# A small attention layer and a mixture of experts on one core: the first batch's entry, one row load and the first two experts are reordered

### What is the reference?

```python
def reference(x, w_attn, w_proj, router, gate, up, down):     # x: 8 x 512 x 256, 16 heads of 16
    q, k, v = split(layernorm(x) @ w_attn)
    att = softmax(where(causal, q @ k.T * 0.25, -inf))         # for each batch and head
    x = x + (att @ v) @ w_proj
    xf = layernorm(x).reshape(4096, 256)
    topw, topi = top_k(softmax(xf @ router), 8); topw /= topw.sum()   # 64 experts
    # each expert takes its tokens in order of position, at most CAP of them (the kernel: 128 rows of an expert)
    h = silu(xe @ gate[e]) * (xe @ up[e])                      # 96 hidden units
    out[token] += (h @ down[e]) * weight
    return x + out
```

### Which lines change?

Four things are changed. (1) For batch 0: x is requested first and the weights after it on SyncE's queue (before: on ScalarE's); a tiny activation comes first on ScalarE, so its function table is loaded then; qk jobs 2 and 3 and both v jobs write to PSUM banks of their own; SyncE stores each part as soon as it is there instead of waiting for the third; the stacks of the first half are loaded in two groups of four heads, K by SyncE and Q by ScalarE, and the scores of the first two pairs of heads wait for the first group only; SyncE stores the second half's parts after the second group has landed. (2) The clears of the Ks rows write float32 words, half as many elements. (3) The x rows of batch 7 are requested ahead of the second dozen of expert weights instead of behind it. (4) Experts 0 and 1 are projected, joined and weighed in their own turn, experts from 2 on as before.

```diff
@@ -69,6 +70,7 @@
 RANK_0 = 2
 PW = 1280
 KB_OF_PART = ((0, 3), (1, 2))
+TWO_ONES = struct.unpack("<f", struct.pack("<I", 0x3F803F80))[0]
 WRING = 24
 WROW = 4 * I + C
 
@@ -178,6 +180,8 @@
         s_passed = sem("passed")
         s_pick = sem("pick_ready")
         s_spread = sem("spread_filled")
+        s_table = sem("activation_table_in")
+        s_first = sem("first_heads_in")
         s_zero = sem("zeros_ready")
         s_const = sem("consts_ready")
         s_id0 = sem("const_fill")
@@ -295,6 +299,15 @@
 
         BANK = {(name, k): n % 2 for n, (_, _, name, k, _) in enumerate(JOBS)}
 
+        FIRST_BANK = {("qk", 2): 2, ("qk", 3): 3, ("v", 0): 4, ("v", 1): 5}
+
+        def bank_of(name, k, b):
+
+            n = BANK.get((name, k), 0)
+            return FIRST_BANK.get((name, k), n) if isinstance(b, int) and b == 0 else n
+
+        banks = ps_jobs + ps_max[0:2] + ps_exp
+
         def there(rep, off):
             return 0 <= rep + off < B
 
@@ -314,10 +327,26 @@
             for i in range(B - 1, B + 1):
                 body(i, i)
 
+        def load_rows(eng, b, par, half, run, side, heads=slice(0, H // 2), done=None):
+
+            row, q_slot, k_slot, blocks = run
+            m, st, slot = (1, Ks, k_slot) if side == "K" else (0, Qs, q_slot)
+            h0 = half * H // 2
+            src = parts_d[b, m, half, slot:slot + blocks, :, heads, :]
+            eng.dma_start(st[par][row:row + 2 * D * blocks - 1:2, h0 + heads.start:h0 + heads.stop, :],
+                          src.rearrange("n d h t -> (n d) h t")).then_inc(done or s_stk[half], 16)
+
+        FIRST_HEADS = ((slice(0, GH), 0), (slice(GH, 2 * GH), 1))
+
         block = ctx.enter_context(nc.Block())
 
         @block.sync
         def _(sp):
+            sp.dma_start(xa[:, :, :], x_v[0]).then_inc(s_xa, 16)
+            sp.dma_start(wqkv[:, :, :], w_attn.rearrange("(a p) n -> p a n", p=P)).then_inc(s_w, 16)
+            sp.dma_start(wp[:, :, :], w_proj.rearrange("(a p) n -> p a n", p=P)).then_inc(s_w, 16)
+            sp.dma_start(wr[:, :, :], w_router.rearrange("(a p) n -> p a n", p=P)).then_inc(s_w, 16)
+
             def body(i, rep):
                 on = lambda off: 0 <= rep + off < B
 
@@ -328,24 +357,24 @@
                         sp.dma_start(Qs[par][KROWS + n:KROWS + n + 1, GH * g:GH * g + GH, :],
                                      npT[GH * n:GH * n + GH, :]).then_inc(s_nrow[g], 16)
 
-                def store_parts(b, k):
-
-                    due(sp, s_p3, 4, b, k + 1)
+                def store_parts(b, k, each=False):
+
+                    if not each:
+                        due(sp, s_p3, 4, b, k + 1)
                     for n in range(3):
+                        if each:
+                            sp.wait_ge((s_p1, s_p2, s_p3)[n], k + 1)
                         slot = n if k % 2 == 0 else 2 - n
                         sp.dma_start(parts_d[b, k % 2, k // 2, slot, :, :, :].rearrange("d h t -> h d t"),
                                      part[n][:, k, :]).then_inc(s_pst, 16)
 
                 def load_stacks(b, par, half, stored):
                     due(sp, s_pst, PST, b, stored, apart=s_passed)
-                    h0 = half * H // 2
-                    for row, q_slot, k_slot, blocks in RUNS:
-                        for m, st, slot in ((1, Ks, k_slot), (0, Qs, q_slot)):
-                            src = parts_d[b, m, half, slot:slot + blocks, :, :, :]
-                            sp.dma_start(st[par][row:row + 2 * D * blocks - 1:2, h0:h0 + H // 2, :],
-                                         src.rearrange("n d h t -> (n d) h t")).then_inc(s_stk[half], 16)
-
-                if on(1) and not (isinstance(i, int) and i == 0):
+                    for run in RUNS:
+                        for side in "KQ":
+                            load_rows(sp, b, par, half, run, side)
+
+                if on(1) and not (isinstance(i, int) and i <= 0):
                     due(sp, s_xn, TT, i, TT)
                     sp.dma_start(xa[:, :, :], x_v[i + 1]).then_inc(s_xa, 16)
                 first_batch = isinstance(i, int) and i == -1
@@ -367,10 +396,16 @@
                     negmax_rows(i, rep % 2, 0)
                 for half in range(2):
                     if on(1):
-                        store_parts(i + 1, 2 * half)
-                        store_parts(i + 1, 2 * half + 1)
-                        if first_batch:
-                            load_stacks(i + 1, (rep + 1) % 2, half, PST // 2 * (half + 1))
+                        store_parts(i + 1, 2 * half, first_batch)
+                        store_parts(i + 1, 2 * half + 1, first_batch)
+                        if first_batch and half == 0:
+                            sp.wait_ge(s_pst, PST // 2)
+                            for heads, n in FIRST_HEADS:
+                                for run in RUNS:
+                                    load_rows(sp, 0, 0, 0, run, "K", heads, (s_first, s_stk[0])[n])
+                            sp.wait_ge(s_stk[0], STK)
+                        if first_batch and half == 1:
+                            load_stacks(0, 0, 1, PST)
                 if on(0):
                     negmax_rows(i, rep % 2, 1)
                 if on(1) and not first_batch:
@@ -397,13 +432,13 @@
                         load_expert(sp, e)
                 if isinstance(i, int) and i == B:
 
+                    sp.wait_ge(s_x2, 2 * (B - 1))
+                    sp.dma_start(xb[:, :, :], x_v[B - 1]).then_inc(s_xb, 16)
                     sp.wait_ge(s_sT, NF * (B - 1))
                     for e in range(WRING // 2, WRING):
                         load_expert(sp, e)
 
             walk(sp, body)
-            sp.wait_ge(s_x2, 2 * (B - 1))
-            sp.dma_start(xb[:, :, :], x_v[B - 1]).then_inc(s_xb, 16)
             sp.wait_ge(s_top, 15 * (B - 1))
             sp.dma_start(table_v[B - 2], row[:, :, :]).then_inc(s_rowst, 16)
             sp.wait_ge(s_x2, 2 * B)
@@ -492,7 +527,7 @@
                 if isinstance(i, int) and i == -1:
 
                     pool.wait_ge(s_p3, 4)
-                    pool.memset(Ks[1][KROWS:P, :, :], 1.0).then_inc(s_ones[1], 1)
+                    pool.memset(Ks[1][KROWS:P, :, :].bitcast(F32), TWO_ONES).then_inc(s_ones[1], 1)
                     pool.wait_ge(s_ones[1], 1)
 
             walk(pool, body)
@@ -500,9 +535,8 @@
 
         @block.scalar
         def _(act):
-            act.dma_start(wqkv[:, :, :], w_attn.rearrange("(a p) n -> p a n", p=P)).then_inc(s_w, 16)
-            act.dma_start(wp[:, :, :], w_proj.rearrange("(a p) n -> p a n", p=P)).then_inc(s_w, 16)
-            act.dma_start(wr[:, :, :], w_router.rearrange("(a p) n -> p a n", p=P)).then_inc(s_w, 16)
+            act.wait_ge(s_zero, 1)
+            act.activation(junk[:, 0:1], spread[:, 0:1], ACT.Identity).then_inc(s_table, 1)
             act.wait_ge(s_vones, 2)
 
             def norm(out, src, shift, rstd, s_in, s_out, b, t):
@@ -512,7 +546,7 @@
                                scale=rstd[:, t:t + 1]).then_inc(s_out, 1)
 
             def take(name, k, b, par):
-                ps_job = ps_jobs[BANK.get(("qk" if name == "part1" else name, k), 0)]
+                ps_job = banks[bank_of("qk" if name == "part1" else name, k, b)]
                 job_a = ps_job[:, :].rearrange("p (a t) -> p a t", a=CC)
                 job_b = ps_job[:, :].bitcast(BF16)
                 if name == "norm1":
@@ -591,6 +625,12 @@
                                 c = T * (f % 2)
                                 dst, src = pT[:, at, c:c + T], ps_exp[n % 2][:, :]
                             act.activation(dst, src, ACT.Exp, scale=SCALE).then_inc(s_exp, 1)
+                        if isinstance(i, int) and i == -1 and (p, f) == (6, 0):
+
+                            act.wait_ge(s_pst, PST // 2)
+                            for heads, n in FIRST_HEADS:
+                                for run in RUNS:
+                                    load_rows(act, 0, 0, 0, run, "Q", heads, (s_first, s_stk[0])[n])
                         for name, k, off in ACT_AT.get((p, f), ()):
                             if name == "ch" and isinstance(i, int) and i == B:
                                 continue
@@ -641,7 +681,7 @@
                 return mm
 
             def job(name, k, b):
-                ps_job = ps_jobs[BANK[name, k]]
+                ps_job = banks[bank_of(name, k, b)]
                 job_b = ps_job[:, :].bitcast(BF16)
                 if name == "xnT":
                     due(pe, s_xn, TT, b, 2 * k + 2)
@@ -699,11 +739,15 @@
 
             def body(i, rep):
 
-                last = {BANK[j[2], j[3]]: (j, i - 1) for j in JOBS if there(rep - 1, j[4])}
+                last = {bank_of(j[2], j[3], i - 1 + j[4]): (j, i - 1) for j in JOBS if there(rep - 1, j[4])}
+                if isinstance(i, int) and i == 0:
+                    pe.wait_ge(s_rest, 4)
                 for p in range(PAIRS):
                     for f in range(FP):
                         if there(rep, 0):
 ```

(28 more changed lines are left out.)

### Where does the old version spend its time?

The page is one execution under the profiler, slowest core; times in us unless marked ns, Lnnn a source line. Parts: engine busy times, 40 slices in busy tenths (PEclk is TensorE's granted clock), DMA queues, the critical chain, the costliest instruction groups (busy, mean ns, idle before and its releaser), DMA issues. The chain is left out here.

```text
span 767.9 us, 15338 instructions
## 1 busy us (share of the span) xinstructions
PE 608.3 (79%) x4062; PEld 366.0 (48%) x4062; DVE 534.7 (70%) x2186; ACT 384.0 (50%) x816; POOL 350.3 (46%) x535
## 2 busy tenths in 40 slices
PE   2588899899999997999999995743688777787740
PEld 1233345446545544545545452332577666665630
DVE  1577668678889988789989993479376555666530
ACT  2326576576776784676786675522233322333310
POOL 3504343253352351352352432210688887888870
PEclk9967999999999999899999998895699999999985
DMA  3445517228228128128227106650499888855557
GB/s 113 122 126 156 141 35 202 69 90 226 81 79 226 66 89 218 62 77 217 81 84 194 64 3 187 187 177 34 112 204 206 186 178 182 192 94 93 93 63 226
DMA packets 75197, 100.52 MB, mean 131 GB/s; under 512 B 8800, under 2 KB 69600, under 8 KB 71904
## 3 DMA queue, kind: packets, MB, share of 16 engines
q1 hardware_dynamic: 61872, 77.36, 35.6%
q0 software_dynamic: 12288, 18.88, 14.5%
q10 hardware_dynamic: 944, 3.21, 1.2%
HBM read 68.22 MB, written 35.00 MB: 134 GB/s over the span
## 5 line engine op out<-in xcount | busy, mean ns | idle before, releaser
L1033 DVE CUSTOM_DVE_ANT_0 junk<-ps_max,causal 128x512 bf16<-128x512 f32 (+3 forms) x512 | 226.3, 484 | 42.9 <-PE ps_max L737 40.0
L474 POOL TENSOR_SCALAR_AFFINE_SELECT pT<-pT 128x256 f32<-128x256 f32 (+1 forms) x320 | 116.3, 371 | 237.9 <-ACT pT L593 235.6
L593 ACT ACTIVATE pT<-ps_exp 128x512 f32<-128x512 f32 x320 | 179.8, 593 | 83.1 <-PE ps_exp L753 82.1
L737 PE MATMUL ps_max<-Ks,Qs 96*128 96x512 bf16 (+3 forms) x512 | 128.3, 315 | 16.5 <-DMA Qs<-parts_d 8.3
L753 PE MATMUL ps_exp<-Qs,Ks 99*128 99x512 bf16 (+3 forms) x512 | 125.2, 307 | 9.3 <-DMA Qs<-npT 8.1
L1149 POOL DMA_INDIRECT acc_d<-ys,dst_idx x64 | 101.5, 1585 | 26.6 <-issue 17.0
L768 PE MATMUL ps_pv<-pT,Va 128*32 128x512 f32 (+3 forms) x1024 | 98.8, 458 | 2.6 <-ACT oT L527 2.6
L737 PEld LDWEIGHTS ps_max<-Ks,Qs 96*128 96x128 bf16 x512 | 43.9, 100 | 117.9 <-DVE rowmax L1033 50.5
L1139 POOL DMA_INDIRECT xe<-table_d,src_idx x64 | 63.5, 993 | 40.4 <-DVE src_idx L1164 21.2
L1303 PE MATMUL ps_h<-xeT,expert_weights 128*96 128x128 f32 x512 | 72.1, 287 | 0.0
L1188 DVE SCALAR_TENSOR_TENSOR gated<-th,ps_h 96x128 f32<-96x128 f32 x64 | 18.1, 283 | 70.5 <-ACT th L1236 70.5
(11 more groups left out here) (151 smaller groups left out, 989.6 us busy)
## 6 DMA issues: line engine op xcount, KB each, us to landing
parts_d<-part SPq DMA_DIRECT2D x96, 128.0 KB
Ks<-parts_d SPq DMA_DIRECT2D x16, 384.0 KB, 4.3
Qs<-parts_d SPq DMA_DIRECT2D x16, 384.0 KB, 5.3
expert_weights<-in_L_ffn_gate_proj_dram SPq DMA_DIRECT2D x64, 96.0 KB, 2.5
expert_weights<-in_L_ffn_up_proj_dram SPq DMA_DIRECT2D x64, 96.0 KB, 2.9
expert_weights<-in_L_ffn_down_proj_dram SPq DMA_DIRECT2D x64, 96.0 KB, 3.1
table_d<-row SPq DMA_DIRECT2D x8, 640.0 KB, 3.3
xa<-in_L_attn_x_dram SPq DMA_DIRECT2D x8, 512.0 KB, 6.5
```

The lines of the kernel that those rows point to most:

```text
L474: pool.affine_select(out=diag, in_=diag, compare_op=ALU.is_ge, fill=0.0, base=0, pattern=[[0, blocks], [1, P]], channel_multiplier=-1)\
L593: act.activation(dst, src, ACT.Exp, scale=SCALE).then_inc(s_exp, 1)
L737: mm = pe.matmul(ps_max[n % MBANKS][:, at:at + w], Qs[par][0:KROWS, h, P * qb:P * qb + P], Ks[par][0:KROWS, h, 0:w], start=True, stop=True)
L1033: dve.tensor_tensor_reduce(junk[:, o:o + w], ps_max[n % MBANKS][:, at:at + w], causal[:, T - w:T], 1.0, 0.0, ALU.add, ALU.max, rowmax[:, q ...
```

### How fast was the old version?

| | |
|---|---|
| runs (three) | 769.38 us median, 764.84 to 770.96 |
| the profiled execution | 769.69 us, span 767.9 us |
| busy, share of the span | PE 79%, DVE 70%, ACT 50%, POOL 46% |
| POOL scatter-adds L1149, x64 | mean 1585 ns; the 15 that start from 540 to 600 us: first 552.2, last 597.1 |
| POOL gathers L1139, x64 | mean 993 ns |
| VectorE clear of Ks rows L1052, before batch 0's scores | 28.59 to 35.47 us |
| store of x parts, batch 0, first half | last of 6 issued by 28.17 us |

### What was expected?

Batch 0's entry, batch 7's tail and the GpSimd-paced expert half were taken to set the end, one behind the other. 769.4 - 7.4 - 2.2 + 4.2 = 764.0 us, range 756.5 to 770.0.

### Faster or slower?

Change in run time: -0.57%.

The changed kernel took 763.9 us (median; 757.95 to 766.9), the kernel before 768.31 us: a ratio of 0.9943, 95% interval 0.9923 to 0.9963, so about 4.4 us or 0.6% faster. The profiled execution after took 766.90 us, the longest of its 20 runs, with a span of 765.1 us, 2.8 us under the span before.

What follows compares the result with a forecast made beforehand.

Steps and rivals of the forecast that it cites:

- The entry: Batch 0's start up to the first score matmul: about 7.4 us sooner in sum, scores from about 32.5 us.
- The early request of x: Batch 0's entry: loading x ahead of the weights should give about 1.5 us.
- The table load: Batch 0's entry: loading ScalarE's function table early should give 1.28 us.
- the loads of four heads: Batch 0's entry: half the bytes ahead of the first scores should take 2 to 3 us from the load.
- storing each part at once: Batch 0's entry: the last store leaves right behind the third part, about 2 us sooner.
- The second half's parts: Batch 0: stored later now, but about 20 us of maxima just cover their round trip.
- The tail: Batch 7: VectorE idled 2.22 us for its x rows; the earlier request gives all of it.
- The experts: Expert half, paced by GpSimd: early weighing brings the third add about 4.2 us later, carried to the end.
- the gates of experts 1, 2 and 3: Expert half, TensorE: these gate matmuls slide by about 1.9, 4.9 and 4.9 us, as VectorE matches behind weighing.
- The third output: Expert half: output 2 had some 1.3 us of slack, so the third add comes about 4.2 us later.
- its worse case: Entry gain all eaten by half-by-half loading and later second half, slow clock stretching experts' delay to 5.7 us: 772.9 us.
- The first add's early start: Expert half: weighing expert 0 at once brings the first add near 549 us; only a shift of all adds counts.

### Why the prediction came out right, and which of its terms were off

**The main cause.** The change is two effects of opposite sign. The new entry of batch 0 starts the first scores 8.04 us sooner (39.88 to 31.84 us) and batch 7's rows come sooner; weighing experts 0 and 1 at once gives 6.1 us back, since the third scatter-add starts 27.95 instead of 21.85 us behind the expert lists and GpSimd never makes that up. With only the early weighing undone the kernel took 756.4 us, where the kernel before took 766.9 us beside it: 1.2% faster, and the whole change 0.6%. With only the early weighing added to the old kernel it took 772.3 instead of 766.9 us.

**The entry was forecast at 7.4 us, and that held, though two of its parts were off.** It gave 8.04 us in the two traces of the kernels before and after. Over all executions traced, the first scores began at 31.84 to 33.25 us with the new entry (five) and at 39.58 and 39.88 us with the old (two), so it gave 6.3 to 8.0 us. The early request of x was forecast at 1.5 us. VectorE began on x at 4.47 instead of 7.38 us, 2.91 us sooner, and 2.45 us of that reached ScalarE: GpSimd was still filling constants and took up the normalisation at 6.92 us, 0.63 us behind VectorE's means instead of 0.17. The table load, 1.28 us of ScalarE's time, had moved from 11.01 to 0.81 us, as forecast. From the first load to the first score 8.87 us became 6.16, inside the 2 to 3 us forecast for the loads of four heads. The other 1.6 of the 8.04 us are left for storing each part at once, forecast at about 2. VectorE's shorter clear stayed out of the way as forecast: begun at 24.18 us it would, by estimate, have ended at 31.06 us even with its old length of 6.88 us, ahead of the first scores at 31.84. Before the change x and the weights were requested at the same time on two queues, and now the weights stand behind x on one. That this helps x fits what the Trainium skill says in "DMA: Bandwidth & Descriptors", section "Queues, rings and completion order": each of the 16 DMA engines takes turns between the queues it has work for. The 2.91 us agree; no run moved the queue alone.

**The lead carried through the batches.** It was assumed, and the runs bear it out: the new entry, with the shorter clears, alone made the kernel 8.5 us faster (766.9 to 758.4 us), and in the two traces the lead was still 8.18 us when VectorE took batch 6's rows in the tail (482.52 and 474.34 us). The second half's parts, stored later now, did not stop the scores: the trace shows no wait of the score matmuls for them.

**The tail was forecast at 2.2 us, the upper end of what it gave.** The lead grew by 1.8 us between the last projection and the lists (506.40 to 499.43, then 537.00 to 528.25). VectorE's wait for the rows is gone, but in this execution 0.67 us for TensorE took its place, whose 16 projection matmuls took 4.46 us here and 3.62 before. In the three other executions with the early request they took 3.62 us and VectorE did not wait. From the last projection to the lists it took 28.3 to 28.8 us in all four and 29.5 to 30.6 us in the three without the request, so it is worth 0.7 to 2.3 us.

**The experts were forecast to cost 4.2 us and cost 6.1: the term that was mis-sized.** The mechanism held. VectorE's match of the next expert (which rows it shares with its neighbour, and the addresses of an add) stood behind the weighing, and the next gate matmuls wait for it. Measured from the lists, the gates of experts 1, 2 and 3 slid by 1.82, 4.94 and 4.97 us (forecast 1.9, 4.9 and 4.9; the last started from 554.1 us, where the trace before has 553.98). Two sizes were off. The third output, expert 2's, was believed to have 1.3 us of slack ahead of its add; it was 0.61 (from its end to the add 1.50 us before, 0.89 after). And from the gates of expert 3 to the end of the third output it now takes 5.11 us instead of 3.37, 1.74 more: these gates took 1.97 instead of 1.07 us, the projection and the joint matmul 1.06 instead of 0.60. 4.97 + 1.74 - 0.61 = 6.10 us. The forecast's own slide and slack leave 4.9 - 1.3 = 3.6 us; it does not say where the other 0.6 us of its 4.2 come from. It counted a slow clock in its worse case alone, at 5.7 us, and the loss exceeded even that. The size is no chance of one trace: from the lists to the third add it took 27.45 to 27.95 us in three executions with the whole early weighing and 21.61 to 21.85 us in three without. The clock differs between the two traces. In the stretch from 551 to 556 us (length, busy time of PE, PEld, DVE, ACT and POOL with counts, granted TensorE clock, DMA share, GB/s),

```profile
551.00:556.00 5.00, 4.71 (x30) 4.26 (x28) 2.69 (x11) 1.26 (x5) 2.95 (x3) 0.87 0.58 133
```

is the kernel before, and

```profile
551.00:556.00 5.00, 4.91 (x22) 4.04 (x21) 1.88 (x7) 1.04 (x3) 0.00 (x0) 0.52 0.37 99
```

the kernel after: the granted clock was at 0.87 and 0.52 of 2.4 GHz, though the kernel after was 8.75 us ahead at the lists, and GpSimd did nothing in these 5 us. TensorE came to the lists from 9.86 us of idling and ran the first gates at the half level, 1.2 GHz, in both kernels; expert 3's gates ran at the full level before (1.07 us), and only those of expert 5 after. From the gates of expert 0 to those of expert 3 it was busy 9.17 of 10.47 us before and 11.04 of 15.43 us after, broken up by waits. In the Trainium skill, "TensorE: Matmul & The Clock Gate", section "Part 1: The HAM clock gate (the "warmup" mystery)", half clock is the default state and activity lifts it. The traces agree, but no run isolates the share of the clock: with matmuls added on TensorE just ahead of the experts the clock rose but fell again before them, and the kernel took 762.8 us (766.9 us for the kernel before beside it).

**The first add's early start was worth nothing.** It was forecast near 549 us of the kernel before, 12 us behind the lists; it came 13.10 us behind them (before: 15.21), because it also needs expert 1's match, which now stood behind the weighing: GpSimd, done with its first gathers, waited 1.78 us for the address. As forecast, only a shift of all adds counts: the second add kept 7.78 us of lead, the third 2.65, and the last 2.55.

**How the order shares it.** With the match put back ahead of the weighing, and the early projections and weighings kept, the third add came 24.05 us behind the lists and the kernel took 758.6 us: 3.90 of the 6.10 us are the place of the match with what follows from it, 2.20 the rest of the early work.

**The sum.** 769.4 - 7.4 - 2.2 + 4.2 = 764.0 us was near the measured 763.9, and that closeness is in part luck. The kernel before took 768.3 us in its 20 runs and not 769.4, so the gain was 4.4 us where 5.4 had been forecast; and the loss at the experts was taken 1.9 us too small. By the medians of single parts, the entry gave 8.5 us (5.6 to 11.1 by its interval), the row request 2.0, and the early weighing on the old kernel cost 5.4 (3.5 to 8.3). These are too coarse to say which error made up for which.

### What carries over to other kernels?

Where one engine paces a long stage at an even step (here GpSimd, 3.2 us for each expert), serving its first item sooner gains nothing if the second or third comes later: count the whole stage from the first item behind which it never waits again. In a software pipeline such as this one, the operation that lets the next item start belongs ahead of the one that finishes the present item; here the match, ahead of the weighing. When several edits come in one change, ask for each on which stretch it acts: undoing one of them made this change worth 1.2% instead of 0.6%.

### What did the runs show of the hardware that was not expected?

The clear of 32 rows of Ks took 6.88 us as 8192 bf16 elements and 3.47 us as 4096 float32 words with the same bytes in them. On GpSimd the same change took it from 6.92 to 3.51 us: the time went with the count of elements and not with the bytes. And 5.77 us of matmuls on TensorE brought the granted clock to full (1.00 from 520 to 526 us), yet after the 4.30 us idle that followed it was down at 0.57 (526 to 531 us) and then 0.50 (531 to 536), the half level, while TensorE worked again in short pieces.
